# State-space loop: GpSimd's phase difference of a later pair behind the two sums of a pair, and rounded turns in two buffers

## The diff under test

Before, GpSimd's list had the subtraction for pair k+2 ahead of the two sums of pair k. Now it stands behind them, and the copy of inputs in trips 1, 2, 10 and 18, with its wait for the subtractions so far, stands ahead of the sums and waits for one subtraction less. The rounded turns have two buffers instead of one (in the space of `sq`, which the loop does not use otherwise), and ScalarE may write the turns of pair k when the subtraction of pair k-2 is done, where it was that of k-1 before. No operation is added or removed.

```diff
-        turn = sb("turn", [P, BT], where=p4)
+        turn = sq[:].rearrange("p s c n -> p s (c n)")
...
             def ssm_fraction(k):
                 g.wait_ge(m_tu, k + 1)
-                g.tensor_tensor(frac[:, k % 3, :], frac[:, k % 3, :], turn[:], ALU.subtract).then_inc(m_fr, 1)
+                g.tensor_tensor(frac[:, k % 3, :], frac[:, k % 3, :], turn[:, k % 2, :], ALU.subtract).then_inc(m_fr, 1)
...
             for k in range(NP2):
+                if k == 1 or k % CHUNK == 2 and k // CHUNK + 1 < NP2 // CHUNK:
+                    g.wait_ge(m_fr, k + 2)
+                    ssm_inputs(0 if k == 1 else k // CHUNK + 1)
+                ssm_rotate(k)
                 if k + 2 < NP2:
                     ssm_fraction(k + 2)
-                if k == 1 or k % CHUNK == 2 and k // CHUNK + 1 < NP2 // CHUNK:
-                    g.wait_ge(m_fr, k + 3)
-                    ssm_inputs(0 if k == 1 else k // CHUNK + 1)
-                ssm_rotate(k)
...
-                if k >= 1:
-                    act.wait_ge(m_fr, k)
+                if k >= 2:
+                    act.wait_ge(m_fr, k - 1)
                 own.wait()
-                own.step(act.activation(turn[:], frac[:, k % 3, :], ACT.Copy, bias=ROUND))
-                act.activation(turn[:], turn[:], ACT.Copy, bias=-ROUND).then_inc(m_tu, 1)
+                own.step(act.activation(turn[:, k % 2, :], frac[:, k % 3, :], ACT.Copy, bias=ROUND))
+                act.activation(turn[:, k % 2, :], turn[:, k % 2, :], ACT.Copy, bias=-ROUND).then_inc(m_tu, 1)
```

## The computation

```python
dt = softplus(dt_raw + dt_bias)
a = exp(-exp(A_log) * dt)
phi = cumsum(dt, axis=1)[..., None] * rope_freqs        # (B, T, heads, 32)
Bh, Ch = _rope(Bh, phi), _rope(Ch, phi)                 # v1*cos - v2*sin, v1*sin + v2*cos
u = xh * dt[..., None]
def step(h, inp):
    a_t, u_t, b_t, c_t = inp
    h = a_t[..., None, None] * h + u_t[..., None] * b_t[:, :, None, :]
    return h, einsum('bhpn,bhn->bhp', h, c_t)
```

## Where the time went without the edit

| what | before |
|---|---|
| median of 3 runs | 1453.51 us (1452.47 to 1453.51) |
| profiled execution, its own time | 1451.25 us |
| span of its profile | 1449.5 us |
| busy over the span | PE 1189.8 us (82%), DVE 990.1 (68%), POOL 690.9 (48%), ACT 576.4 (40%) |
| share of the chain that ended last | POOL 32%, issue 27%, PE 27%, DVE 10%, ACT 3% |
| stretch 362 to 625 us (most of the loop) | PE 167.61 us busy of 263.00, DVE 224.18, ACT 178.40, POOL 195.22; granted TensorE clock 0.50 |

### Profiler output for the unedited kernel

The page is one execution under the profiler, slowest core; times in us unless marked ns, Lnnn a source line. Parts: engine busy times, 40 slices in busy tenths (PEclk is TensorE's granted clock), DMA queues, the critical chain, the costliest instruction groups (busy, mean ns, idle before and its releaser), DMA issues.

```text
span 1449.5 us, 21739 instructions
## 1 busy us (share of the span) xinstructions
PE 1189.8 (82%) x7472; PEld 617.5 (43%) x7472; DVE 990.1 (68%) x1358; ACT 576.4 (40%) x969; POOL 690.9 (48%) x425
## 2 busy tenths in 40 slices
PE   6787879685566666657999989999999999999981
PEld 3576435332565656653444323333333333333340
DVE  4665464356888888874566667777777777788348
ACT  3222221146776667721222324444444444444310
POOL 1000000202877776712644517776777777776500
PEclk9786899998555555558999969999999999999985
DMA  7000000030443334302111100000000000000000
GB/s 242 1 1 1 0 1 1 0 76 13 128 103 102 103 102 115 93 0 68 51 51 51 36 11 11 12 11 11 11 11 11 17 15 11 11 0 0 1 12 25
DMA packets 33789, 55.06 MB, mean 38 GB/s; under 512 B 10266, under 2 KB 21306, under 8 KB 33732
## 3 DMA queue, kind: packets, MB, share of 16 engines
q1 hardware_dynamic: 33476, 54.26, 13.2%
q10 hardware_dynamic: 256, 0.03, 0.0%
HBM read 52.87 MB, written 1.38 MB: 37 GB/s over the span
## 4 chain that ended last, share of the span: by engine, by line
POOL 32%; issue 27%; PE 27%; DVE 10%; ACT 3%; DMA 1%; POOLq 1%; SPq 0%; ACTq 0%; DVEq 0%
POOL psm L574 7%; POOL psm L577 4%; POOL rb L516 4%; POOL rc L518 4%; PE PS L914 3%; PE PS L923 3%; PE PS L997 3%; POOL frac L510 2%; POOL kvr L564 2%; PE PS L1019 2%; PE PS L934 2%; PE PS L987 2%; POOL kvp L559 2%; POOL kvr L565 2%; DVE rt L1551 1%
## 5 line engine op out<-in xcount | busy, mean ns | idle before, releaser
L1337 ACT ACTIVATE pe<-PS 125x448 f32<-125x448 f32 x384 | 202.4, 547 | 267.7 <-PE PS L988 254.4
L1682 DVE TENSOR_REDUCE rmp<-PS 112x1 f32<-112x500 f32 x384 | 234.5, 671 | 56.6 <-PE PS L974 56.6
L574 POOL TENSOR_TENSOR psm<-pe 125x896 f32<-125x896 f32 x64 | 134.9, 2107 | 122.4 <-ACT pe L1337 121.9
L997 PE MATMUL PS<-pe,kvr 125*64 125x448 f32 x768 | 187.3, 567 | 3.2 <-ACT pe L1337 3.2
L577 POOL TENSOR_TENSOR psm<-psm,pe 125x896 f32<-125x896 f32 x64 | 133.0, 2078 | 41.8 <-ACT pe L1337 39.5
L987 PE MATMUL PS<-qb,khi 128*125 128x448 f16 x384 | 150.1, 391 | 2.2 <-DMA qb<-rmn 2.2
L853 PE MATMUL PS<-rc,rb 64*64 64x56 f32 x2048 | 63.1, 312 | 106.4 <-POOL rc L518 106.4
L988 PE MATMUL PS<-qb,klo 65*125 65x448 f16 x384 | 137.0, 357 | 0.0
L510 POOL TENSOR_TENSOR frac<-frac,turn 128x896 f32<-128x896 f32 x32 | 67.0, 2093 | 119.3 <-ACT turn L1223 119.3
L865 PE MATMUL PS<-uh,mt 128*128 128x32 f32 x512 | 115.6, 402 | 0.0
L974 PE MATMUL PS<-khi,qb 64*112 64x500 f16 x384 | 112.1, 430 | 3.6 <-DVE qb L1674 3.3
(11 more groups left out here) (294 smaller groups left out, 2134.6 us busy)
## 6 DMA issues: line engine op xcount, KB each, us to landing
frac<-time_scratch SPq DMA_DIRECT2D x64, 224.0 KB, 4.3
ab<-decay_scratch SPq DMA_DIRECT2D x64, 224.0 KB, 3.6
kvx<-in_ctx_dram SPq DMA_DIRECT2D x16, 375.0 KB
lwq<-in_Lwq_dram SPq DMA_DIRECT2D x16, 128.0 KB, 2.1
lwo<-in_Lwo_dram SPq DMA_DIRECT2D x16, 128.0 KB, 2.1
lwc<-in_Lwc_dram SPq DMA_DIRECT2D x16, 96.0 KB, 2.1
xT<-in_xT_dram SPq DMA_DIRECT2D x1, 1024.0 KB, 5.1
wg<-in_Wg_dram SPq DMA_DIRECT2D x1, 1024.0 KB, 9.2
```

What stands on the lines that cost most here:

```text
L574: g.tensor_tensor(psm[:, k % 2, :, :], tiles[0], tiles[1], ALU.add).then_inc(c_pa, 1)
L997: mm = pe.matmul(PS[DC * hf:DC * hf + DC, 6, 0:NT], kvr[:, slot, j, DC:2 * DC], pe3[:, (2 * j + hf) % 6, :], start=j == 0, stop=j == KT - 1)
L1337: act.activation(pe3[:, n % 6, :], PS[0:KP, 3 + n % 3, 0:NT], ACT.Exp).then_inc(c_ex, 1)
L1682: v.tensor_reduce(rmp[:, n:n + 1], PS[0:2 * T, n % 3, 0:S // 3], AX, ALU.max).then_inc(c_mr, 1)
```

## Timing with the edit

Run time went down by 2.6%.

| what | before | after |
|---|---|---|
| median | 1452.99 us (1450.77 to 1453.51) | 1414.22 us (1414.03 to 1415.95) |
| ratio to before | | 0.9739, 95% interval 0.9722 to 0.9756 |
| span of the profile | 1449.5 us | 1412.2 us |
| first sum of pair 3 to first sum of pair 29 | 224.74 us | 188.05 us |

The account below looks back on a forecast made before the run. VectorE was to bound the loop at 7.19 us a pair, taking 37.8 us off pairs 3 to 29; with about 1 us either way at the start and up to 1 us per boundary, about 37 us off 1453.5 gave 1416 us, range 1411 to 1426.

Parts of the forecast that it names:

- the ring: State-space loop: sums, mix, y product, y copy, turns and subtraction close a round trip of 16.95 us for two pairs.
- its pace, 7.19 us: State-space loop after the change: VectorE sets the pace, 7.19 us a pair, read from the last pairs' first sums.
- 37.8 us were forecast: Pair 3 to pair 29: 224.74 us before, 26 pairs at 7.19 us are 186.9 us, so 37.8 us go.
- up to 1 us was allowed: Copies of inputs at two chunk boundaries in the loop may cost up to 1 us each.
- The feared other side: In the loop, VectorE and GpSimd stretch each other: VectorE 20% longer, 8.6 us a pair, 1459 us; slower had 0.02.
- the three last pairs: End of the loop: unchanged in the forecast; with VectorE's operations 20% longer they would lose some 6 us.
- the chain through y: State-space loop after the change: sums, mix, y, copy, sine and product, about 13 us for two pairs, below VectorE's work.

## Looking back

### Why the prediction was right

**Main cause.** Before the change the loop ran at 16.95 us for two pairs because GpSimd's list closed a ring: the two sums of a pair stood behind the subtraction for two pairs later, that one waited 4.26 us in every second pair for ScalarE's rounded turns, ScalarE had put those off until it had copied the y product, and the y product stood behind TensorE's mix, which waits for the two sums. With the subtraction behind the sums, the ring is open, and VectorE's own 7.19 us a pair set the pace. In a stretch of two pairs VectorE was busy 14.56 of 16.95 us before and 14.37 of 14.37 us after. The kernel went from 1452.99 to 1414.22 us, 38.8 us less.

**The order does it, not the second buffer.** The forecast counted nothing for the buffer. With the two buffers alone the kernel took 1451.0 us against 1451.9 without them (ratio 0.9999); with the order alone 1414.15 us. In that kernel ScalarE waited 23.8 us from 385 to 560 us for its one buffer, off the path.

**The ring was as the forecast drew it.** It said that ScalarE's late turns come from the y copy ahead of them. With the old order of GpSimd and only the y copy moved behind the turns, the kernel took 1418.8 us, 33.1 us less than before: the same ring opened at another link. A subtraction ahead of the sums is therefore not what costs most; it costs where its input is late. What the last 4.6 us are held by was not tested.

**VectorE sets the pace now and did not before.** The forecast took its pace, 7.19 us, from the distance of the last pairs of the kernel before, which have no subtraction. In the changed kernel the 22 distances away from the copies of inputs are 7.19 us in the mean. Taking half of VectorE's scan, about 1 us, out of each of 30 pairs, so that half of the decay factors are stale, changed nothing that can be measured in the kernel before (1452.0 against 1452.3 us, ratio 1.0002) and took 10.2 us off the changed one (1404.1 us). In the kernel before, it also brought the last pairs, and only these, from 7.19 to 6.53 us, so the pace read from them was VectorE's.

**The sum.** For pair 3 to pair 29, 37.8 us were forecast and 36.7 measured (224.74 to 188.05 us). The missing 1.1 us are the two boundaries where GpSimd copies inputs and is itself nearly full: 0.6 us each, where up to 1 us was allowed. The first sum of pair 3 starts 0.7 us earlier. Together that is the 37.4 us by which the last pair's first sum starts earlier, and the stages behind the loop only moved. The forecast of 1416 us, in a range of 1411 to 1426, lies 1.8 us above the measured 1414.2; the single times of the kernel before spread over 2.7 us, those of the changed one over 1.9.

**The feared other side.** The forecast's strongest way to a slower kernel was that VectorE, now always busy, and GpSimd, busy 12.40 of 14.37 us, stretch each other, with VectorE's operations 20% longer and the kernel at 1459 us. They do not. (By its own 20% the three last pairs would have lost 4.3 us, not some 6, so that way led to about 1457 us.) The medians over the 32 pairs are 1.14 us before and after for each of the four products, and 2.08 and 2.09 us for GpSimd's sums. Of the two rows below, the first is of the kernel before, in its last pairs, while GpSimd stood idle; the second is of the kernel after, while GpSimd's subtraction ran from 472.91 to 475.02 us:

```profile
619.50 1.14 DVE L1549 SCALAR_TENSOR_TENSOR rt<-bcn,bias,PS 128x896 f32<-128x896 f32 x1
```

```profile
473.68 1.14 DVE L1549 SCALAR_TENSOR_TENSOR rt<-bcn,bias,PS 128x896 f32<-128x896 f32 x1
```

The Trainium skill, "GPSIMD Engine Reference", in the table of section 1, "Specifications", and again in "Key points", says that the two engines share their SBUF interfaces and get in each other's way when VectorE works in a two-port mode or reads two inputs from SBUF. Each of VectorE's operations in this loop reads one of its two large inputs from PSUM (`PS` in the rows), so by the part of the rule on two SBUF inputs none was to be expected, and the trace agrees: 1.14 us in both cases. No run here has two SBUF inputs in this loop, and no view shows in which mode VectorE ran, so that such operations do get in each other's way is not tested.

**Where my reckoning was thin.** It named the chain through y (about 13 us for two pairs) as the next limit behind VectorE, and missed the ring through the single buffer of the products: two sums and two products, 6.53 us a pair. For this change it made no difference, as both are below 7.19 us. With half the scan taken out of the changed kernel as well, 10.2 us went instead of the 19 I had worked out from 6.53 us a pair. The ring of the products is no longer than that and is not the reason. Some pairs waited for the cosine of a nearly full ScalarE, which cost 3.9 us over the 22 pairs, and GpSimd filled the two boundaries, another 3.9 us.

### What to carry to other kernels

Where no engine is full, write down the ring: which operation, in each engine's own order, stands ahead of the one that the next engine needs. Here work for a later trip, whose input came late, belonged behind the work that others wait for, and a second buffer gave nothing, since the wait for the buffer was not on that ring. The pace to expect afterwards can sometimes be read from the trace itself, as here, in a prologue or in last trips where the operation in question is missing, and then each near limit has to be added up, not just the first, and the trips with extra work apart from the others.

### What the runs showed beyond that

A wait of 23.8 us in the loop (ScalarE for its one buffer, with the order alone changed) cost nothing measurable, and some 29 us of VectorE work taken away in the kernel before gained nothing measurable, while in the changed kernel the same cut gained a third of its size. Neither the total of a wait nor the busy time of an engine gave the price; the ring did. At the quicker pace the loop's transfers rose from 110 to 128 GB/s, and in the changed kernel all engines' waits for a transfer in the loop add up to 0.4 us.
